# Global attention with its scores and projections as three f32r products, in a finer order of the stage

## The chip, the cores and the metric

One Trainium2 chip, eight cores. Each core runs the same program on its own two of the 16 sequences; nothing is exchanged between cores. The metric is the time of one execution on the device in microseconds, that of the slowest core. A core has five engines with queues of their own: TensorE (matrix products and transposes, into PSUM), VectorE, ScalarE, GpSimd and SyncE, which issues the DMA transfers. They wait for each other by semaphores alone.

## The reference, cut to what matters

```
x: (16, 512, 128) f32
x = x + attention(layernorm(x))        # the stage that is changed
x = x + two_layer_window_stack(layernorm(x))

attention: xn = layer_norm(x) * gamma + beta
           q, k, v = xn @ Wq, xn @ Wk, xn @ Wv       # 16 heads of 64
           att = q k^T / 8 + slope(head) * -|i - j|  # 512 x 512 per head
           out = softmax(att) @ v;  out @ Wo
```

Everything is f32.

## The kernel before, in words

The program has three parts: statistics of the first layer norm, the global attention (`global_attention`, changed), and a windowed stack of two layers (`windowed_stack`, not touched). In the stack, projections already run as three f32r products: an operand is split into a high part, rounded to f32r, and a low part, the difference, and high x high, high x low and low x high are added up in PSUM (L891 to L893).

The global attention handles 16 *pairs*: two sequences, eight pairs of heads each (`G = 16`, index `g`). Tokens lie transposed in `xnT` (128 features x 512 tokens). For a pair, queries and keys are one product each with 128 weight columns: two heads of 64, which then lie in the two halves of the 128 partitions. They are evicted from PSUM by ScalarE into `qT` and `kT` (L383, L390). For each of four query tiles of 128 rows (`q`), `scores(g, q)` (L227) makes two products, one per head, each out of its half of the partitions and into its own PSUM bank. VectorE adds the distance bias and takes the row maximum (`bias`, L478), ScalarE takes the exponential (`exponential`, L409) into `prob`. TensorE turns the probabilities in 128 x 128 transposes: `turn(g, k)` (L241) makes four for each head, for key tile `k`; ScalarE copies the even head's result to `PT` (`take_even`, L417), VectorE the odd head's (`take_odd`, L488). `mix(g, k)` (L253) multiplies with the values, one product per head, each into its half of the partitions of `o_ps`, over four key tiles. VectorE scales by the reciprocal sums (`scale_mixed`, L507), which go through DRAM (`r_rows`, `Rs`) on SyncE's queue. The output projection adds up pairs (`output_tokens`, L296, for the first sequence; `output_pair`, L306, for the second).

The order is written out by hand, one loop over `g` in each engine's block. TensorE's turn of the loop is: scores of the next pair, rows 0 and 1; mixing tiles 2 and 3 of the pair before; turn 0; queries of pair g+2; turn 1; a block of values; scores rows 2 and 3; mixing tiles 0 and 1; turn 2; keys of pair g+2; turn 3. Values of the next half sequence are made in pairs 0 to 11 only. The opening ahead of the loop handles pair 0's scores and the first values. Four PSUM banks hold scores, two the transposes (one per head), one the mixing, one everything else (`m_ps`).

While this stage runs, weights of the stack arrive on SyncE's queue, and ScalarE and VectorE split six thirds of them in pairs 9 to 14 (`split_high`, `split_low`, L1607 on); GpSimd only scales a table (`scale_rope`, L1619).

Of the kernel before, what the change touches and what calls it, by code (L numbers as in the profile page):

```python
# [97 lines left out]
def global_attention(nc, ctx, X, H, norm, mean, rstd, ident, dist, gb, wqkv, wo, loaded, side):  # L98
# [11 lines left out]
    SC_BANKS, BIASED, PTN, OTN = 4, 4, 3, 11  # L110
# [4 lines left out]
    xnT = sb("xnT", [P, NB, S])  # L115
    V = sb("V", [P, NT, NH * DH])
    qT = sb("qT", [P, 2, S])
    kT = sb("kT", [P, 2, S])
    biased = sb("biased", [P, BIASED, S])
    negmax = sb("negmax", [P, G * 8])  # L120
    prob = sb("prob", [P, 2, 8, S])
    sums = sb("sums", [P, G, 8])
# [3 lines left out]
    Rs = sb("Rs", [P, 2, S])  # L126
# [10 lines left out]
    xn_ready = sem("xn_ready")  # L137
    v_done = sem("v_done")
# [3 lines left out]
    q_copied = sem("q_copied")  # L142
    k_copied = sem("k_copied")
# [13 lines left out]
    x_added = sem("x_added")  # L157

# [11 lines left out]
    with nc.Block() as block:  # L170

        @block.gpsimd
        def _(pool):
            side.scale_rope(pool)

        @block.sync
        def _(sp):
            for g in range(G):

                sp.wait_ge(rinv_turned, g + 1)  # L180
                for i in range(P // BLK):
                    sp.dma_start(r_rows[g % 2, :, i * BLK:(i + 1) * BLK],
                                 rinvT[i * BLK:i * BLK + 2 * NT, g % 2, :]).then_inc(r_written, 16)
                sp.wait_ge(r_written, P // BLK * 16 * (g + 1))
                if g >= 2:

                    sp.wait_ge(out_scaled, g - 1)
                rows = r_rows[g % 2].rearrange("(h q) t -> h (q t)", h=2)
                for h in range(2):
                    sp.dma_start(Rs[h * DH:(h + 1) * DH, g % 2, :], rows[h:h + 1, :].broadcast_to([DH, S]))\  # L190
# [3 lines left out]
                if NPAIR <= g < NPAIR + 6:  # L194
                    side.third(sp, g - NPAIR)
# [6 lines left out]
        def _(pe):  # L202
# [6 lines left out]
            def project_queries(g, bank):  # L209
                seq, p = g // NPAIR, g % NPAIR  # L210
                pe.wait_ge(xn_ready, seq + 1)
                nc.tensor.matmul(bank, wqkv[:, p * P:(p + 1) * P], xnT[:, seq, :],
                                 start=True, stop=True).then_inc(q_done, 1)

            def project_keys(g, bank):
                seq, p = g // NPAIR, g % NPAIR
                c = NH * DH + p * P
                nc.tensor.matmul(bank, wqkv[:, c:c + P], xnT[:, seq, :], start=True, stop=True).then_inc(k_done, 1)

            def project_values(n, bank):  # L220
                seq, half, j = n // 8, n % 8 // NT, n % NT
                c = 2 * NH * DH + half * S
                pe.wait_ge(xn_ready, seq + 1)
                nc.tensor.matmul(bank, xnT[:, seq, j * P:(j + 1) * P], wqkv[:, c:c + S],
                                 start=True, stop=True).then_inc(v_done, 1)

            def scores(g, q):  # L227
                if g >= G:
                    return
                if q == 0:  # L230
                    pe.wait_ge(q_copied, g + 1)
                    pe.wait_ge(k_copied, g + 1)
                for h in range(2):
                    n = 8 * g + 2 * q + h
                    if n >= SC_BANKS:

                        pe.wait_ge(biased_done, n - SC_BANKS + 1)
                    nc.tensor.matmul(sc_ps[:, n % SC_BANKS, :], qT[ROWS[h], g % 2, q * P:(q + 1) * P],  # L238
                                     kT[ROWS[h], g % 2, :], start=True, stop=True).then_inc(score_done[h], 1)

            def turn(g, k):  # L241
                for h in range(2):
                    if k == 0:
                        pe.wait_ge(exp_done, 8 * g + 7 + h)
                    if NT * g + k >= 1:

                        pe.wait_ge(pt_copied[h], NT * g + k)
                    for q in range(NT):
                        ins = nc.tensor.transpose(pt_ps[:, h, q * P:(q + 1) * P],  # L249
                                                  prob[:, g % 2, NT * h + q, k * P:(k + 1) * P], ident[:])  # L250
                    ins.then_inc(turned[h], 1)

            def mix(g, k):  # L253
                if g < 0:
# [15 lines left out]
            def next_queries(g):  # L270
                if g + 2 >= G:
                    return

                if g == 2:
# [5 lines left out]
            def next_values(g):  # L280
# [3 lines left out]
                pe.wait_ge(q_copied, g + 3)  # L284
                project_values(value_slot(g), m_ps[:])

            def next_keys(g):
                if g + 2 >= G:
                    return

                pe.wait_ge(q_copied, g + 3)
# [4 lines left out]
            def output_tokens(g):  # L296

                q = lump_slot(g)
                pe.wait_ge(k_copied, g + 3)
# [26 lines left out]
            for q in range(NT):  # L326
                scores(0, q)
                if q == 0:
                    pe.wait_ge(q_copied, 2)
# [6 lines left out]
            for g in range(G):  # L336
                scores(g + 1, 0)
                scores(g + 1, 1)
                mix(g - 1, 2)
                mix(g - 1, 3)  # L340
                if g == 0:
                    pe.wait_ge(v_copied, NT)
                turn(g, 0)
                next_queries(g)
                turn(g, 1)
                next_values(g)
                if g == G - 1:
                    for p in range(5):
                        output_pair(p)

                scores(g + 1, 2)
                scores(g + 1, 3)
                if g == G - 1:
                    output_pair(5)
                mix(g, 0)
                mix(g, 1)
                turn(g, 2)
                next_keys(g)
                if g == G - 1:
                    output_pair(6)  # L360
                turn(g, 3)
                if g == 1:
                    pe.wait_ge(k_copied, g + 3)
                    turn_tokens(1)
                if lump_slot(g) is not None:
                    output_tokens(g)
            mix(G - 1, 2)
            mix(G - 1, 3)
# [3 lines left out]
        def _(act):  # L372
            def affine_tokens(seq):
                act.wait_ge(xT_ready, seq + 1)
                nc.scalar.activation(xnT[:, seq, :], m_ps[:], ACT.Identity, bias=gb[:, 1:2],
                                     scale=gb[:, 0:1]).then_inc(xn_ready, 1)

            def copy_queries(g, bank):
                if g >= G:
# [3 lines left out]
                nc.scalar.activation(qT[:, g % 2, :], bank, ACT.Copy, scale=dist[:, DW + p:DW + p + 1])\  # L383
                    .then_inc(q_copied, 1)

            def copy_keys(g):
# [3 lines left out]
                nc.scalar.activation(kT[:, g % 2, :], m_ps[:], ACT.Copy).then_inc(k_copied, 1)  # L390
# [9 lines left out]
            def exponential(g, q, h):  # L400
# [3 lines left out]
                act.wait_ge(biased_done, n + 1)  # L404
                if g >= 2 and q == 0:

                    act.wait_ge(turned[h], NT * (g - 1))
                i = NT * h + q
                nc.scalar.activation(prob[:, g % 2, i, :], biased[:, n % BIASED, :], ACT.Exp, bias=negmax[:, n:n + 1],  # L409
                                     scale=-1.0, accum_out=sums[:, g, i:i + 1]).then_inc(exp_done, 1)  # L410

            def take_even(g, k):
                n = NT * g + k
# [10 lines left out]
            copy_queries(0, pt_ps[:, 0, :])  # L424
            copy_queries(1, m_ps[:])
            copy_values(0, o_ps[:])
            exponential(0, 0, 0)
            copy_keys(1)
# [6 lines left out]
            for g in range(G):  # L435
                if g == 2:
                    affine_tokens(1)
                if 0 <= g - NPAIR - 1 < 6:
                    side.split_high(act, g - NPAIR - 1)
                for h in range(2):  # L440
                    exponential(g + 1, 0, h)
                exponential(g + 1, 1, 0)
                take_even(g, 0)
                exponential(g + 1, 1, 1)
                copy_queries(g + 2, m_ps[:])
                take_even(g, 1)

                if value_slot(g) is not None:
                    copy_values(value_slot(g), m_ps[:])
                for h in range(2):  # L450
                    exponential(g + 1, 2, h)
                exponential(g + 1, 3, 0)
                take_even(g, 2)
                exponential(g + 1, 3, 1)
                copy_keys(g + 2)
                take_even(g, 3)

        @block.vector
        def _(dve):
# [8 lines left out]
            def bias(g, q, h):  # L468
# [5 lines left out]
                if n >= BIASED:  # L474
# [6 lines left out]
                    accum_out=negmax[:, n:n + 1]).then_inc(biased_done, 1)  # L481

            def take_odd(g, k):
                n = NT * g + k
# [5 lines left out]
            def invert(g):  # L490
                dve.wait_ge(exp_done, 8 * (g + 1))
# [3 lines left out]
                nc.vector.reciprocal(rinv[:, g % 2, 0:2 * NT], sums[:, g, :]).then_inc(rinv_ready, 1)  # L495
# [3 lines left out]
            def scale_mixed(g):  # L499
                if g < 0:  # L500
# [6 lines left out]
                nc.vector.tensor_tensor(oT[:, g % OTN, :], o_ps[:], Rs[:, g % 2, :], ALU.mult).then_inc(out_scaled, 1)  # L507
# [6 lines left out]
            def stack_step(i):  # L514
# [9 lines left out]
            dve.wait_ge(k_done, 1)  # L524
            nc.vector.tensor_copy(kT[:, 0, :], pt_ps[:, 1, :]).then_inc(k_copied, 1)
            dve.wait_ge(loaded.dist, 16)
            for q in range(NT):
                for h in range(2):
                    bias(0, q, h)
            dve.wait_ge(rinv_zeroed, 1)  # L530
# [1195 lines left out]
```

## Time and profile before

| | us |
|---|---|
| median of 3 runs | 479.92 (478.89 to 480.62) |
| profiled execution | 478.58 |
| its span, slowest core | 476.8 |
| busy: TensorE, VectorE, ScalarE, GpSimd | 421.4, 338.4, 314.8, 143.5 |

The span runs from the first to the last instruction of the slowest core; the profiled execution has 1.8 us around it. The global attention takes it from about 10 us to 261 us, the windowed stack the rest. In the lines of a trace PE is TensorE's products, PEld its weight loads, DVE VectorE, ACT ScalarE, POOL GpSimd. An f32 product appears as two matmul instructions, an f32r product as one. In a timeline, a line gathers consecutive instructions of one kind; its duration reaches to the end of the last one, which overlaps the next line, so the cost of a block is read from its start to the next line's start.

### The profile page before, as it was taken

The numbers are of one execution on the slowest core, as the hardware profiler recorded it, in microseconds if no ns is written. First come the engines' busy times: TensorE is split into PE (matmuls) and PEld (weight loads), VectorE is DVE, ScalarE is ACT, GpSimd is POOL, SyncE is SP. The second block draws the span as 40 slices with busy tenths as digits, with TensorE's granted clock in tenths as the row PEclk, the third lists the DMA queues.
The fourth block names the chain that finished last, engine by engine and source line by source line (L and its number), as shares of the span: only waits on it lengthen the run. The fifth ranks groups of instructions, "written<-read, shape, count | busy, mean of one in ns | idle before, by whom it ended". The sixth has DMA issues, their size and how long they took to land. (4 is left out here: it accounts for less than half of the span.)

```text
span 476.8 us, 9477 instructions; the slowest of 8 cores (472.3 to 476.8 us)
## 1 busy us (share of the span) xinstructions
PE 421.4 (88%) x3032; PEld 261.9 (55%) x3032; DVE 338.4 (71%) x1193; ACT 314.8 (66%) x825; POOL 143.5 (30%) x133
## 2 busy tenths in 40 slices
PE   0999999999999999999998477869898999898766
PEld 0335445445445465545465255648676777777654
DVE  4267555666665655677752978888999999998741
ACT  1687667667767565757741356857988889897631
POOL 0000004000000000000000558777778787787300
PEclk9999999999999999999999568897999999999987
DMA  7102322112111011101100021020101202020010
GB/s 214 50 3 76 76 59 49 39 27 53 34 27 44 14 35 44 46 14 33 45 24 22 1 45 24 7 51 13 34 20 29 52 7 56 3 45 19 7 34 22
DMA packets 22017, 17.87 MB, mean 37 GB/s; under 512 B 11300, under 2 KB 16336, under 8 KB 21968
## 3 DMA queue, kind: packets, MB, share of 16 engines
q1 hardware_dynamic: 21968, 17.26, 14.2%
q8 instruction: 25, 0.41, 0.3%
q14 instruction: 24, 0.20, 0.2%
HBM read 11.94 MB, written 0.59 MB: 26 GB/s over the span
## 5 line engine op out<-in xcount | busy, mean ns | idle before, releaser
L409 ACT ACTIVATE prob<-biased,negmax 128x512 f32<-128x512 f32 x128 | 91.3, 714 | 46.2 <-DVE negmax L478 45.9
L478 DVE CUSTOM_DVE_ANT_0 biased<-sc_ps,dist 128x512 f32<-128x512 f32 x128 | 81.1, 687 | 36.3 <-PE sc_ps L238 36.3
L249 PEld LDWEIGHTS pt_ps<-ident,prob 128*128 128x128 f32 x512 | 57.0, 141 | 43.3 <-issue 22.3
L488 DVE COPY PT<-pt_ps 128x512 f32<-128x512 f32 x64 | 44.2, 691 | 49.8 <-PE pt_ps L249 49.8
L249 PE MATMUL pt_ps<-ident,prob 128*128 128x128 f32 x512 | 68.7, 277 | 1.3 <-ACT PT L417 1.3
L238 PE MATMUL sc_ps<-kT,qT 64*128 64x512 f32 x256 | 64.7, 617 | 0.0
L266 PE MATMUL o_ps<-PT,V 128*64 128x512 f32 x256 | 62.2, 605 | 0.0
L1187 ACT ACTIVATE w_prob<-w_biased,w_negmax 128x128 f32<-128x128 f32 x128 | 49.9, 397 | 16.1 <-DVE w_negmax L1297 16.1
L786 POOL MEMSET w_kT<- 128x512 f32 x1 | 0.5, 524 | 185.3 <-POOLq L170 185.3
L417 ACT ACTIVATE PT<-pt_ps 128x512 f32<-128x512 f32 x64 | 38.0, 594 | 22.2 <-PE pt_ps L249 22.1
L841 POOL TENSOR_TENSOR w_prob<-w_prob,w_rinv 128x512 f32<-128x512 f32 x32 | 36.3, 1133 | 41.4 <-DVE w_rinv L1306 41.4
L238 PEld LDWEIGHTS sc_ps<-kT,qT 64*128 64x128 f32 x256 | 22.1, 186 | 30.0 <-issue 26.2
L266 PEld LDWEIGHTS o_ps<-PT,V 128*64 128x64 f32 x256 | 15.4, 136 | 41.0 <-issue 39.4
L1297 DVE CUSTOM_DVE_ANT_0 w_biased<-w_s_ps,mask 128x128 f32<-128x128 f32 x128 | 29.2, 284 | 3.6 <-PE w_s_ps L986 3.4
L1624 POOL TENSOR_TENSOR l_rope<-l_rope,l_scl 128x256 f32<-128x256 f32 x8 | 5.6, 734 | 70.4 <-DMA l_scl<-in_L_ffn_k_scale_dram 70.4
L1187 ACT ACTIVATION_READ_ACCUMULATOR w_prob<-w_biased,w_negmax 128x1 f32 x128 | 24.9, 195 | 0.0
L409 ACT ACTIVATION_READ_ACCUMULATOR prob<-biased,negmax 128x1 f32 x128 | 24.1, 188 | 0.0
L998 PE MATMUL w_pt_ps<-ident,w_prob 128*128 128x128 f32 x128 | 21.1, 290 | 3.2 <-POOL w_prob L841 3.1
L1085 PE MATMUL w_x_ps<-l_w,w_hid 128*128 128x128 f32 (+1 forms) x96 | 13.9, 299 | 10.4 <-issue 7.1
L1285 DVE COPY w_PT<-w_pt_ps 128x512 f32<-128x512 f32 x32 | 21.8, 681 | 1.5 <-PE w_pt_ps L998 1.5
L805 POOL TENSOR_TENSOR w_k_cos<-w_k_raw,l_rope 128x512 f32<-128x512 f32 x16 | 20.9, 1306 | 3.2 <-ACT w_k_raw L1155 3.1
L820 POOL TENSOR_TENSOR w_q_raw<-w_q_cos,w_q_sin 128x512 f32<-128x512 f32 x16 | 20.4, 1276 | 1.8 <-DVE w_q_sin L1316 1.3
(156 smaller groups left out, 875.6 us busy)
## 6 DMA issues: line engine op xcount, KB each, us to landing
Rs<-r_rows SPq DMA_DIRECT2D x32, 128.0 KB, 3.0
w_V_even<-w_V SPq DMA_DIRECT2D x28, 128.0 KB, 2.3
thirds<-in_L_ffn_wqkv_dram SPq DMA_DIRECT2D x6, 256.0 KB, 3.4
r_rows<-rinvT SPq DMA_DIRECT2D x64, 1.0 KB
l_rope<-in_c_rope_dram SPq DMA_DIRECT2D x2, 512.0 KB, 5.3
l_w<-in_L_ffn_w_dram SPq DMA_DIRECT2D x2, 341.0 KB
X<-in_x_dram SPq DMA_DIRECT2D x2, 256.0 KB, 3.8
wqkv<-in_L_attn_Wq_dram SPq DMA_DIRECT2D x1, 512.0 KB, 5.2
```

The lines of the kernel that those rows point to most:

```text
L238: nc.tensor.matmul(sc_ps[:, n % SC_BANKS, :], qT[ROWS[h], g % 2, q * P:(q + 1) * P], kT[ROWS[h], g % 2, :], start=True, stop=True).then_in ...
L249: ins = nc.tensor.transpose(pt_ps[:, h, q * P:(q + 1) * P], prob[:, g % 2, NT * h + q, k * P:(k + 1) * P], ident[:])
L266: ins = nc.tensor.matmul(o_ps[ROWS[h], :], V[:, k, c:c + DH], PT[:, h, n % PTN, :], start=(k == 0), stop=(k == NT - 1))
L409: nc.scalar.activation(prob[:, g % 2, i, :], biased[:, n % BIASED, :], ACT.Exp, bias=negmax[:, n:n + 1], scale=-1.0, accum_out=sums[:, g, ...
L417: nc.scalar.activation(PT[:, 0, n % PTN, :], pt_ps[:, 0, :], ACT.Copy).then_inc(pt_copied[0], 1)
L478: nc.vector.tensor_tensor_reduce(out=biased[:, n % BIASED, :], in0=sc_ps[:, n % SC_BANKS, :], in1=dist[:, c:c + S], scale=slope(head), sca ...
L488: nc.vector.tensor_copy(PT[:, 1, n % PTN, :], pt_ps[:, 1, :]).then_inc(pt_copied[1], 1)
L841: nc.gpsimd.tensor_tensor(prob[:, n % 2, h], prob[:, n % 2, h], rinv[:, n % 2, h, :].rearrange("p (h o) -> p h o", o=1) .broadcast_to([P, ...
L998: ins = nc.tensor.transpose(pt_ps[:, p * P:(p + 1) * P], prob[:, n % 2, h, p, :], ident[:])
L1187: nc.scalar.activation(prob[:, n % 2, h, p, :], biased[:, n % 2, h, p, :], ACT.Exp, bias=negmax[:, n % 2, h, p:p + 1], scale=-1.0, accum_o ...
L1285: nc.vector.tensor_copy(PT[:, n % 2, h], pt_ps[:].rearrange("p (c t) -> p c t", c=FPAIR))\
L1297: nc.vector.tensor_tensor_reduce(out=biased[:, n % 2, h, p, :], in0=s_ps[:, h, p * P:(p + 1) * P], in1=mask[:, min(j, 1), :], scale=-1.0, ...
```

## The change

- Operands of scores and projections are kept as a high part (f32r) and a low part: `xh`, `xl` (tokens), `wh`, `wl` (weights), `qh`, `ql`, `kh`, `kl`. A product is three f32r products. Projections of pairs 0 and 1 and the first four value blocks stay whole in f32.
- GpSimd splits the tokens of each sequence and the weights, the weights in eight pieces.
- ScalarE evicts the high part of queries and keys; VectorE subtracts it from PSUM for the low part.
- The weights now lie in the buffer of `prob` for odd pairs; the first exponential of pair 1 waits until GpSimd has split them all. `xnT` holds one sequence, `Rs` one pair, `biased` three tiles (four before).
- The loops of TensorE, ScalarE and VectorE are ordered anew, in smaller steps.

The core of the diff, statements joined on a line, without most waits and small helpers:

```diff
+SPLITS = ((HALF, S), (C + HALF, C + S), (2 * C + S, 3 * C), (S, C), (C + S, 2 * C),
+          (0, HALF), (C, C + HALF), (2 * C, 2 * C + S))
...
 # GpSimd
+split_normed(0); split_weights(0); split_weights(1)
+for i in range(2, 5): split_weights(i)          # behind loaded.wv
+split_weights(5); split_weights(6)              # behind q_done, k_done of pairs 0 and 1
+split_weights(7); split_normed(1)               # behind the first four value blocks
 side.scale_rope(pool)
...
+def split_weights(i):
+    a, z = SPLITS[i]
+    nc.gpsimd.tensor_copy(wh[:, a:z], wqkv[:, a:z]).then_inc(w_high, 1)
+    pool.wait_ge(w_high, i + 1)
+    nc.gpsimd.tensor_tensor(wl[:, a:z], wqkv[:, a:z], wh[:, a:z].bitcast(F32),
+                            ALU.subtract).then_inc(w_low, 1)
...
 # SyncE, in the loop over g
-if g >= 2: sp.wait_ge(out_scaled, g - 1)
+if g >= 1: sp.wait_ge(out_scaled, g)
...
 # TensorE
+nc.tensor.matmul(bank, wh[:, c:c + P], xh[:, seq, :], start=True, stop=False)
+nc.tensor.matmul(bank, wh[:, c:c + P], xl[:, seq, :], start=False, stop=False)
+return nc.tensor.matmul(bank, wl[:, c:c + P], xh[:, seq, :], start=False, stop=True)
...
+for i, (a, b) in enumerate(((qh, kh), (qh, kl), (ql, kh))):      # scores(g, q)
+    for h in range(2):
+        n = 8 * g + 2 * q + h
+        if i == 0 and n >= SC_BANKS:
+            pe.wait_ge(biased_done, n - SC_BANKS + 1)
+        ins = nc.tensor.matmul(sc_ps[:, n % SC_BANKS, :], a[ROWS[h], g % 2, q * P:(q + 1) * P],
+                               b[ROWS[h], g % 2, :], start=(i == 0), stop=(i == 2))
...
+for K in range(0, 17):
+    turn(K - 1, 2, 1)                 # turn(g, k, h): one head
+    if K - 1 == 1: turn_tokens(1)
+    output_tokens(K - 1)
+    if K - 1 == G - 1: output_pair(6)
+    mix(K - 1, 1); turn(K - 1, 3, 0); turn(K - 1, 3, 1)
+    next_scores(K + 1, 0); next_queries(K); next_scores(K + 1, 1)
+    mix(K - 1, 2)
+    if K == G - 1: output_pair(0) ... output_pair(5)
+    turn(K, 0, 0); turn(K, 0, 1); mix(K - 1, 3)
+    next_values(K)
+    next_scores(K + 1, 2); next_scores(K + 1, 3)
+    next_keys(K)
+    turn(K, 1, 0); turn(K, 1, 1); mix(K, 0); turn(K, 2, 0)
...
 # ScalarE: exponential(g, q, h)
+if g == 1 and n == 8: act.wait_ge(w_low, len(SPLITS))
...
+for K in range(0, 17):
+    take_even(K - 1, 2); next_exponential(K, 3, 0); split_weights(K - 2)
+    take_even(K - 1, 3); next_exponential(K, 3, 1)
+    if K == 2: affine_tokens(1)
+    copy_next_queries(K); next_exponential(K + 1, 0, 0)
+    take_even(K, 0); next_exponential(K + 1, 0, 1)
+    next_values(K); next_exponential(K + 1, 1, 0); next_exponential(K + 1, 1, 1)
+    copy_next_keys(K); take_even(K, 1)
+    next_exponential(K + 1, 2, 0); next_exponential(K + 1, 2, 1)
...
 # VectorE
+for K in range(0, 17):
+    add_tokens(K - 1); take_odd(K - 1, 3); stack_step(K - 1, 3)
+    next_bias(K + 1, 0, 0); next_bias(K + 1, 0, 1); split_weights(K - 2)
+    lower_next_queries(K)
+    next_bias(K + 1, 1, 0); next_bias(K + 1, 1, 1)
+    invert(K); take_odd(K, 0); stack_step(K, 0)
+    if K == 0: normalise(1)
+    scale_mixed(K - 1)
+    next_bias(K + 1, 2, 0); next_bias(K + 1, 2, 1); take_odd(K, 1); stack_step(K, 1)
+    lower_next_keys(K); next_bias(K + 1, 3, 0); take_odd(K, 2); stack_step(K, 2)
+    next_bias(K + 1, 3, 1)
```

Low parts are made by `lower_queries` (a scalar_tensor_tensor: bank times scale minus high) and `lower_keys` (a tensor_tensor subtraction), both out of PSUM. The opening ahead of the loops is as before, but ScalarE now also evicts pair 0's keys, and VectorE makes three low parts there for queries 0, keys 0 and queries 1, and a fourth (keys 1) behind the first two biases.

## Rows read from the trace of the kernel before

**Rows 1.** The page, part 1: busy time, share of the span and instructions of each engine.

```profile
PE 421.4 (88%) x3032; PEld 261.9 (55%) x3032; DVE 338.4 (71%) x1193; ACT 314.8 (66%) x825; POOL 143.5 (30%) x133
```

**Rows 2.** Windows, one period: length, busy time (instructions) by engine, clock, DMA share, GB/s.

```profile
101.20:115.33 14.13, 14.13 (x73) 6.78 (x71) 8.85 (x23) 9.92 (x24) 0.00 (x0) 1.00 0.23 46
```

**Rows 3.** TensorE's timeline, the same period: start, duration, engine, line, operation, count.

```profile
101.20 1.09 PE L249 MATMUL pt_ps<-ident,prob 128*128 128x128 f32 x8
102.14 1.02 PE L212 MATMUL m_ps<-xnT,wqkv 128*128 128x512 f32 x2
103.00 1.04 PE L249 MATMUL pt_ps<-ident,prob 128*128 128x128 f32 x8
103.94 1.12 PE L224 MATMUL m_ps<-wqkv,xnT 128*128 128x512 f32 x2
105.00 1.99 PE L238 MATMUL sc_ps<-kT,qT 64*128 64x512 f32 x8
106.91 1.94 PE L266 MATMUL o_ps<-PT,V 128*64 128x512 f32 x8
108.78 1.09 PE L249 MATMUL pt_ps<-ident,prob 128*128 128x128 f32 x8
...
110.57 1.04 PE L249 MATMUL pt_ps<-ident,prob 128*128 128x128 f32 x8
111.54 1.99 PE L238 MATMUL sc_ps<-kT,qT 64*128 64x512 f32 x8
```

**Rows 4.** Timeline of all engines, the opening of the stage.

```profile
11.74 0.78 ACT L375 ACTIVATE xnT<-m_ps,gb 128x512 f32<-128x512 f32 x1 [2.50 <-PE m_ps L206]
...
23.42 1.13 PE L238 MATMUL sc_ps<-kT,qT 64*128 64x512 f32 x4
...
24.48 1.12 PE L224 MATMUL pt_ps<-wqkv,xnT 128*128 128x512 f32 x2
...
28.15 0.70 ACT L409 ACTIVATE prob<-biased,negmax 128x512 f32<-128x512 f32 x1
...
29.12 1.09 PE L249 MATMUL pt_ps<-ident,prob 128*128 128x128 f32 x8
...
40.48 1.99 PE L238 MATMUL sc_ps<-kT,qT 64*128 64x512 f32 x8
```

**Rows 5.** TensorE's timeline in the later stage, an f32r product of three passes.

```profile
340.56 0.50 PE L891 MATMUL w_k_ps<-l_wqkv_high,w_hT_high 128*128 128x512 f32 x1
340.89 0.40 PE L892 MATMUL w_k_ps<-l_wqkv_low,w_hT_high 128*128 128x512 f32 x1
341.13 0.39 PE L893 MATMUL w_k_ps<-l_wqkv_high,w_hT_low 128*128 128x512 f32 x1
341.45 0.34 PE L1019 MATMUL w_o_ps<-w_PT,w_V_even 128*64 128x64 f32 x4
```

**Rows 6.** TensorE's timeline, a period without values and the last pairs.

```profile
208.43 1.02 PE L212 MATMUL m_ps<-xnT,wqkv 128*128 128x512 f32 x2
...
221.52 1.02 PE L212 MATMUL m_ps<-xnT,wqkv 128*128 128x512 f32 x2
...
233.67 1.09 PE L249 MATMUL pt_ps<-ident,prob 128*128 128x128 f32 x8
235.02 1.19 PE L249 MATMUL pt_ps<-ident,prob 128*128 128x128 f32 x8 [0.25 <-ACT PT L417]
```

**Rows 7.** The page, part 5, VectorE: busy us, mean ns of one, idle before.

```profile
L478 DVE CUSTOM_DVE_ANT_0 biased<-sc_ps,dist 128x512 f32<-128x512 f32 x128 | 81.1, 687 | 36.3 <-PE sc_ps L238 36.3
```

**Rows 8.** GpSimd's groups by line, then line 1624 (duration ns min/median/max, starts).

```profile
L805 POOL TENSOR_TENSOR w_k_cos<-w_k_raw,l_rope 128x512 f32<-128x512 f32 x16 | 20.9, 1306 | 3.2 <-ACT w_k_raw L1155 3.1
...
L786 POOL MEMSET w_kT<- 128x512 f32 x1 | 0.5, 524 | 185.3 <-POOLq L170 185.3
...
L1624 POOL TENSOR_TENSOR l_rope<-l_rope,l_scl x8: 730/734/740, 70.8 to 75.6; 128x256 f32<-128x256 f32 x8
L1624 POOLq MODIFY_POOL_CONFIG  x2: 11/11/11, 10.0 to 10.0; - x2
```

More of the change, by code:

```diff
@@ L230, in scores @@
                 if q == 0:
[L231 to L251, printed above, removed]
+                    pe.wait_ge(q_low, g + 1)
@@ new lines, in turn @@
+            def turn(g, k, h):
+                if not 0 <= g < G:
+                    return
+                if g == 0 and k == 0:
+                    pe.wait_ge(v_copied, NT)
+                if k == 0:
+                    pe.wait_ge(exp_done, 8 * g + 7 + h)
+                if NT * g + k >= 1:
+                    pe.wait_ge(pt_copied[h], NT * g + k)
+                for q in range(NT):
+                    ins = nc.tensor.transpose(pt_ps[:, h, q * P:(q + 1) * P],
+                                              prob[:, g % 2, NT * h + q, k * P:(k + 1) * P], ident[:])
+                ins.then_inc(turned[h], 1)
@@ L253, in mix, with next_scores @@
+            def next_scores(g, q):
+                if 1 <= g < G:
+                    scores(g, q)
             def mix(g, k):
-                if g < 0:
+                if not 0 <= g < G:
                     return
@@ L334, in _ @@
                     project_values(q + 1, pt_ps[:, q % 2, :])
[L336 to L348, printed above, removed]
-                        output_pair(p)
[L351 to L368, printed above, removed]
+            for K in range(0, 17):
+                turn(K - 1, 2, 1)
+                if K - 1 == 1:
+                    pe.wait_ge(k_low, 4)
+                    turn_tokens(1)
+                output_tokens(K - 1)
+                if K - 1 == G - 1:
+                    output_pair(6)
+                mix(K - 1, 1)
+                turn(K - 1, 3, 0)
+                turn(K - 1, 3, 1)
+                next_scores(K + 1, 0)
+                next_queries(K)
+                next_scores(K + 1, 1)
+                mix(K - 1, 2)
+                if K == G - 1:
+                    for p in range(6):
+                        output_pair(p)
+                turn(K, 0, 0)
+                turn(K, 0, 1)
+                mix(K - 1, 3)
+                next_values(K)
+                next_scores(K + 1, 2)
+                next_scores(K + 1, 3)
+                next_keys(K)
+                turn(K, 1, 0)
+                turn(K, 1, 1)
+                mix(K, 0)
+                turn(K, 2, 0)
             output_pair(NPAIR - 1)
@@ L433, in _ @@
                     exponential(0, q, h)
-            for g in range(G):
-                if g == 2:
-                    affine_tokens(1)
[L438 to L456, printed above, removed]
+            for K in range(0, 17):
+                take_even(K - 1, 2)
+                next_exponential(K, 3, 0)
+                split_weights(K - 2)
+                take_even(K - 1, 3)
+                next_exponential(K, 3, 1)
+                if K == 2:
+                    affine_tokens(1)
+                copy_next_queries(K)
+                next_exponential(K + 1, 0, 0)
+                take_even(K, 0)
+                next_exponential(K + 1, 0, 1)
+                next_values(K)
+                next_exponential(K + 1, 1, 0)
+                next_exponential(K + 1, 1, 1)
+                copy_next_keys(K)
+                take_even(K, 1)
+                next_exponential(K + 1, 2, 0)
+                next_exponential(K + 1, 2, 1)
         @block.vector
@@ L490, in invert @@
             def invert(g):
+                if not 0 <= g < G:
+                    return
                 dve.wait_ge(exp_done, 8 * (g + 1))
```

263 lines of the change are left out of this document (186 added, 77 removed).

## Prediction

> **What bounds the kernel now.** I read the page's busy times first, then the windows, then TensorE's timeline block by block. TensorE is the busiest engine of the page [rows 1]; the stage that the change touches runs from about 12 us to about 261 us. The window of one whole period of its loop shows TensorE busy for all 14.13 of 14.13 us at granted clock 1.00 (the 2.4 GHz level), VectorE for 8.85 and ScalarE for 9.92 [rows 2]. So in this stage a wait of VectorE or ScalarE costs nothing, and a change is worth what it takes off TensorE's sequence. That sequence is a chain of blocks, and the time from the start of one to the start of the next repeats to 0.01 us from period to period [rows 3].
>
> **What a block costs.** A score block of two query rows takes 105.00 to 106.91 = 1.91 us [rows 3]; a block of one row in the opening takes 23.42 to 24.48 = 1.06 [rows 4]. The second row therefore costs 0.86 (two f32 passes of 0.43, both heads side by side in the two halves of the array), and the block as such about 0.20. A mixing block of two key tiles takes 1.87 (106.91 to 108.78): two times 0.86 and 0.15 for the block. A query or key projection takes 0.86 (102.14 to 103.00), a value projection 1.06 including its change to the scores. Eight transposes take 0.87 (102.14 is 0.94 after 101.20): 0.06 more behind a mixing block, and 0.10 more where the next block uses the array in parts (110.57 to 111.54 = 0.97) [rows 3].
>
> The f32r pass stands in the later stage of this same kernel, at the same clock: 0.24 us from start to start inside a product (340.89 to 341.13; 0.22 to 0.24 over the others of that stretch, I take 0.23), 0.33 for the first pass behind a block that used the array in parts, 0.32 for the last pass ahead of one, so 0.89 for a product of three passes between two such blocks (340.56 to 341.45) [rows 5].
>
> **The change, part by part.** (1) *Scores.* Three f32r passes replace two f32 ones. If both heads still run side by side, a row costs 0.69 instead of 0.86. But the new order no longer has two blocks of two rows in each period; it has one, two, and a single row: S0, then the query projection, then S1, later S2 and S3 together. With 0.20 for each block that is 0.89 + 0.89 + 1.58 = 3.36, where 2 x 1.91 = 3.82 stood. (2) *Projections.* Query and value blocks now stand between blocks that use the array in parts: 0.89 each by rows 5. The key block goes before transposes: 0.33 + 0.23 + 0.23 = 0.79. Sum 2.57, where 0.86 + 0.86 + 1.06 = 2.78 stood. (3) *Mixing* is not made cheaper, and its four key tiles are now four blocks: 4 x (0.86 + 0.15) = 4.04, where 3.74 stood. (4) *Transposes.* Three of the four blocks lie between blocks in parts, 0.87 + 0.06 + 0.10 = 1.03, the fourth behind the keys, 0.97: 4.06, where 3.79 stood. The period of after is 3.36 + 2.57 + 4.04 + 4.06 = 14.03 us against 14.13: the passes save 1.2 us, and the finer order hands nearly all of it back. Without values (pairs 12 and on) it is 13.14 against 221.52 - 208.43 = 13.09 [rows 6]. Eleven periods with values give -1.1, two without +0.1.
>
> The Trainium skill speaks against the new order too: by "TensorEngine Tiling (Array Packing)", Key Properties, changing the tiling mode drains the engine. Here the rows give the 0.15 to 0.20 us of a block in parts as its price; if every change were free, as the passes alone would suggest, the sum would be that of the first rival below.
>
> (5) *VectorE and ScalarE* get two subtractions of 128x512 in each period (low parts of queries and keys). No f32r subtraction out of PSUM stands in the stage; the nearest row is the bias, 687 ns for the same shape, also out of PSUM [rows 7]. 8.85 + 1.38 = 10.2 us of VectorE, ScalarE unchanged near 9.9, both under 14.0. Their bounds are 0.3 us (an eviction cannot be free) and 1.4 us (double the row) each; at the upper end VectorE has 11.7 and still has room. I went through the new queues in order once. The narrowest places are the third transpose pair, which needs VectorE's copy of the pair before: transposes end at 1.03, the copy can start 0.2 later and ends at 1.9, TensorE comes back at 2.6. Three instead of four biased buffers make a bias wait for the exponential three before it; that one ends 0.5 us or more ahead everywhere. The single buffer of reciprocal rows still leaves SyncE most of a period for its two transfers. I cost these at nothing; cover gone, the fourth rival has the price.
>
> (6) *GpSimd.* The first exponential of pair 1 now waits until all weights are split, as its buffer holds them. GpSimd starts when the tokens are ready, 11.74 + 0.78 = 12.5 [rows 4], and has nine pieces, each a copy to f32r and a subtraction: five of 512 columns, four of 256. Subtractions: 1.3 us at 512 and 0.73 at 256 by rows. A copy has no row; below it lies the memset of 128x512, 0.52, above it two times the 0.73 us of 256 columns, 1.47 [rows 8]. I take 0.6, near the memset, since a copy has one input where the subtraction has two. Sum 5 x 1.9 + 4 x 1.08 = 13.8, and 18 hand-overs of 0.1 us (an estimate from the gaps of GpSimd's rows) 1.8: the weights are split at about 28.1. The last exponential of pair 0 ends at 28.9 [rows 4] and the query copy follows; ScalarE comes to the waiting instruction at 29.2 to 29.5. So nothing is paid; with all 18 at 1.47 or 0.73 it is 12.5 + 20.5 + 1.8 = 34.8, some 5.6 us late, and behind ScalarE's wait stand the copies that TensorE's transposes need.
>
> The skill's "GPSIMD Engine Reference", Engine selection, calls one-input work roughly line-rate; by that the copy would be nearer the memset, and the sum the same.
>
> (7) *Opening.* Before, the first scores of pair 2 start at 40.48, after 11.36 us from the first transposes at 29.12. Pair 0 is paced there by ScalarE (two exponentials and a copy in each 2.1 us), so it ends about where it did; transposes can start at 28.4. The query projection of pair 2 now lies ahead of them in idle time. What follows: T0 0.93, 0.8 waiting for the low part of the query, values 0.89, S2 and S3 1.58, keys 0.79, T1 0.97, mixing 1.01, T2 1.03, mixing 1.01, T3 1.03 = 10.0. Scores at 38.4: -2.1 us. (8) *Second sequence.* Its normalised tokens are made on ScalarE behind two exponentials, and the query block of that round comes for them some 1.0 us early: +1.0, once. (9) *End.* From the scores of pair 15 on, the output products and the last wait stay. Scores save 2 x 0.33 = 0.7. Eight single mixing blocks stand for four double ones: +0.4 (the last double stays). Transposes cost 0.1 more in their blocks, but three times one transposition no longer stands straight behind another and waits for its copy, 233.67 to 235.02 where a block takes 0.93 [rows 6]: 3 x 0.42 = 1.3 saved. Sum: -1.4 us (-0.66 + 0.44 + 0.1 - 1.26).
>
> All parts: -2.1 - 1.1 + 0.1 + 1.0 - 1.4 = -3.5 us. The profiled execution took 478.58 us (span 476.8), so 475.1. The median of the runs lies 1.34 above that execution: **476.4 us**.
>
> **Rivals.** *First: changes of mode cost less in the new order* (loads of weights drawn ahead). Without the cost of the seven added ones, 0.17 us each by rows 3, a period is 1.2 us shorter, 13 periods 15.6: 461. For it: inside a product the weight loads are hidden wholly. Against: the blocks in parts show their 0.15 to 0.20 without exception. Chance 0.15. *Second: the two heads' f32r passes do not run side by side.* No row shows f32r in half of the array's rows; all f32r rows use 128. Then a row costs six passes, 1.38, and a period 2.8 us more, fifteen periods 41: 517. It decides early: above 0.25 us for the pass of both heads (3.5 us over 180 passes is 0.02) the gain is gone. Against: f32 has the two heads side by side, or the second row of rows 3 could not cost 0.86 for four passes of 0.43. Chance 0.1. *Third: GpSimd is late.* Each us past 29.2 stops ScalarE and then TensorE for one: 2 us gives 478.4, 5.6 gives 482.0, slower than before; it passes zero at 3.5. For it: the copy has no row, nor has a first use of GpSimd soon after its set-up. Against: the nearest rows end in time. Chance 0.15.
>
> The skill has a rule that would do this ("GPSIMD Engine Reference", Instruction dispatch: the first call of a freshly loaded kernel pays about 6 us without a visible instruction). Counted from the engine's set-up at 10.0 us, the splits would start at 16.0, 3.5 us later and end 2.4 too late, an estimate from that page: 478.8. In this trace the set-up lies 60 us ahead of the first use [rows 8], so no row shows it.
>
> *Fourth: the new order leaves waits of 0.3 us in each period*, for the copies of transposed probabilities behind VectorE's subtractions: 13 x 0.3 = 3.9, 480.3. Against: the slack above. Chance 0.1.
>
> **How the numbers follow.** The forecast has 0.5, with its own range 473.5 to 479.5. Less than 0.3% (1.4 us) a measurement of this kernel can't tell from no change. Faster: three quarters of the forecast, all of the first rival, a little of the third: 0.55. Slower: the second, a third of the third, half of the fourth: 0.20. The same: 0.25. The range 466 to 484 leaves out the second rival and half of the first, 0.18.
>
> **What will show it.** Start to start: single score rows 0.89 and a double 1.58 (second rival: 1.58 and 2.96); mixing singles 1.01; a period of 14.0 without idle TensorE. GpSimd's last weight subtraction ends before 29 us, and ScalarE's first exponential of pair 1 doesn't wait for it. A period under 13 or over 15 us, or more than 0.3 us of idle TensorE in one, makes the prediction wrong.

## Result and the profile after

| | before | after |
|---|---|---|
| median of four runs each, us | 479.55 (478.89 to 480.62) | 474.44 (473.22 to 476.10) |
| ratio, 95% interval | | 0.9892 [0.9858, 0.9926] |
| profiled execution, us | 478.58 | 473.22 |
| its span, slowest core, us | 476.8 | 471.4 |

Faster by 5.1 us (1.1%); the interval allows 3.5 to 6.8. The forecast was 476.4. Where a kernel below was executed more than once, executions in which one die (four of the cores) had a lower granted clock are left out; there is one, 483.82 us, of the run with the passes ordered by head.

The page of after, part 1 (busy time, share of the span, instructions). It answers [rows 1]: TensorE falls by 4.8 us, VectorE, with its 32 subtractions, rises by 18.6.

```profile
PE 416.6 (88%) x3200; PEld 274.7 (58%) x3200; DVE 357.0 (76%) x1224; ACT 312.4 (66%) x826; POOL 159.1 (34%) x153
```

One period with values, as a window of after (length; busy time and instructions of PE, PEld, DVE, ACT and POOL; clock, DMA share, GB/s), against [rows 2]. TensorE is still busy throughout and still at granted clock 1.00. The period has become 14.04 instead of 14.13 us, VectorE has 10.06 instead of 8.85.

```profile
102.10:116.14 14.04, 14.04 (x84) 7.78 (x82) 10.06 (x25) 9.76 (x23) 0.00 (x0) 1.00 0.19 45
```

TensorE's timeline in that period (start, duration, engine, line, operation, count), against [rows 3]. From start to start: a double score block takes 102.99 to 104.58 = 1.59, a single one 110.42 to 111.31 = 0.89, the query projection 111.31 to 112.20 = 0.89, the key projection 104.58 to 105.38 = 0.80. Transposes take 0.97 behind the keys and 1.02 between blocks in parts (107.36 to 108.38), a mixing block of one key tile 1.01 (106.35 to 107.36).

```profile
102.99 0.50 PE L307 MATMUL sc_ps<-kh,qh 64*128 64x512 f32 x2
...
104.58 0.50 PE L275 MATMUL m_ps<-xh,wh 128*128 128x512 f32 x1
...
105.38 1.03 PE L323 MATMUL pt_ps<-ident,prob 128*128 128x128 f32 x8
106.35 1.08 PE L344 MATMUL o_ps<-PT,V 128*64 128x512 f32 x4
107.36 1.09 PE L323 MATMUL pt_ps<-ident,prob 128*128 128x128 f32 x8
108.38 1.08 PE L344 MATMUL o_ps<-PT,V 128*64 128x512 f32 x4
...
110.42 0.50 PE L307 MATMUL sc_ps<-kh,qh 64*128 64x512 f32 x2
...
111.31 0.50 PE L275 MATMUL m_ps<-xh,wh 128*128 128x512 f32 x1
...
112.20 0.50 PE L307 MATMUL sc_ps<-kh,qh 64*128 64x512 f32 x2
```

TensorE's waits from the first transposes to the end of the stage, without those of the stack's first products (what waited, for whom; us in total, times, longest). No wait belongs to the periods: the 0.9 is the last output product, which before had too, the 0.8 is pair 4's query projection, once, and the 0.2 is in the opening.

```profile
...
PE sc_ps L394 <- DVE oT L653: 0.9, 1, 0.9
PE m_ps L275 <- issue: 0.8, 1, 0.8
PE m_ps L289 <- DVE ql L594: 0.2, 1, 0.2
```

The opening in after's timeline: GpSimd begins at 13.00 and has its last piece behind a wait for the values; its last weight subtraction ends at 26.85 + 1.30 = 28.15, and the exponential that waits for it starts at 29.75, straight behind ScalarE's work, without a wait. Scores of pair 2 start 9.61 us after the first transposes, where 11.36 stood [rows 4].

```profile
13.00 0.61 POOL L202 CAST xh<-xnT 128x512 fp32r<-128x512 f32 x1 [12.56 <-DMA prob<-in_L_attn_Wk_dram]
...
26.16 0.61 POOL L195 CAST wh<-prob 128x512 fp32r<-128x512 f32 x1 [0.88 <-PE pt_ps L285]
26.85 1.30 POOL L197 TENSOR_TENSOR wl<-prob,wh 128x512 fp32r<-128x512 f32 x1
...
29.18 0.67 ACT L465 ACTIVATE qh<-m_ps,dist 128x512 fp32r<-128x512 f32 x1
...
29.39 1.09 PE L323 MATMUL pt_ps<-ident,prob 128*128 128x128 f32 x8
...
29.75 0.71 ACT L495 ACTIVATE prob<-biased,negmax 128x512 f32<-128x512 f32 x1
...
39.00 0.50 PE L307 MATMUL sc_ps<-kh,qh 64*128 64x512 f32 x2
```

Stretch by stretch, read from the starts of the same blocks in all eight cores (medians, us):

| from | to | before | after | change | predicted |
|---|---|---|---|---|---|
| first projection | first transposes | 16.65 | 16.20 | -0.45 | -0.7 |
| first transposes | scores of pair 2 | 11.36 | 9.59 | -1.77 | -1.4 |
| scores of pair 2 | scores of pair 4 | 28.71 | 29.32 | +0.61 | +0.8 |
| scores of pair 4 | scores of pair 15 | 160.69 | 159.74 | -0.95 | -0.8 |
| scores of pair 15 | first product of the stack | 31.85 | 30.66 | -1.19 | -1.4 |
| first product of the stack | end of the core | 211.90 | 212.30 | +0.40 | 0 |

The changed stage gained 3.7 us where 3.5 were forecast. The remaining 1.4 us between that and the 5.1 of the medians don't lie in it; they lie mainly in which core is the slowest, below.

### The profile page after: what moved, and what is told of

Same layout as the page of the kernel before. It is cut to its first block and busy times, and to the rows that moved or that the text cites. A ratio compares the mean times of both kernels' runs of the same rounds, so it can differ in the third digit from the quotient of the medians.

```text
span 471.4 us, 9924 instructions; the slowest of 8 cores (468.9 to 471.4 us)
## 1 busy us (share of the span) xinstructions
PE 416.6 (88%) x3200; PEld 274.7 (58%) x3200; DVE 357.0 (76%) x1224; ACT 312.4 (66%) x826; POOL 159.1 (34%) x153
## 5 line engine op out<-in xcount | busy, mean ns | idle before, releaser
L584 DVE CUSTOM_DVE_ANT_0 biased<-sc_ps,dist 128x512 f32<-128x512 f32 x128 | 84.0, 686 | 15.5 <-PE sc_ps L307 12.7
L323 PEld LDWEIGHTS pt_ps<-ident,prob 128*128 128x128 f32 x512 | 56.0, 141 | 40.7 <-ACT PT L525 21.9
L344 PE MATMUL o_ps<-PT,V 128*64 128x512 f32 x256 | 68.9, 617 | 0.0
L307 PE MATMUL sc_ps<-kh,qh 64*128 64x512 f32 x128 | 30.3, 469 | 0.0
L307 PE MATMUL sc_ps<-kl,qh 64*128 64x512 f32 x128 | 25.2, 391 | 0.0
L307 PE MATMUL sc_ps<-kh,ql 64*128 64x512 f32 x128 | 25.1, 389 | 0.0
L307 PEld LDWEIGHTS sc_ps<-kh,qh 64*128 64x128 f32 x128 | 11.9, 183 | 18.0 <-issue 9.5
```

Of the source, the lines that this page charges most:

```text
L307: ins = nc.tensor.matmul(sc_ps[:, n % SC_BANKS, :], a[ROWS[h], g % 2, q * P:(q + 1) * P], b[ROWS[h], g % 2, :], start=(i == 0), stop=(i == 2))
L323: ins = nc.tensor.transpose(pt_ps[:, h, q * P:(q + 1) * P], prob[:, g % 2, NT * h + q, k * P:(k + 1) * P], ident[:])
L344: ins = nc.tensor.matmul(o_ps[ROWS[h], :], V[:, k, c:c + DH], PT[:, h, n % PTN, :], start=(k == 0), stop=(k == NT - 1))
L584: nc.vector.tensor_tensor_reduce(out=biased[:, n % BIASED, :], in0=sc_ps[:, n % SC_BANKS, :], in1=dist[:, c:c + S], scale=slope(head), sca ...
```

## Experiments

### A coarse order again, with the new products

```diff
-next_scores(K + 1, 0); next_queries(K); next_scores(K + 1, 1)
-mix(K - 1, 2); turn(K, 0, 0); turn(K, 0, 1); mix(K - 1, 3)
-next_values(K); next_scores(K + 1, 2); next_scores(K + 1, 3)
+next_scores(g + 1, 0); next_scores(g + 1, 1); mix(g - 1, 2); mix(g - 1, 3)
+turn(g, 0); next_queries(g); turn(g, 1)
+next_scores(g + 1, 2); next_scores(g + 1, 3); next_keys(g); mix(g, 0); mix(g, 1)
+turn(g, 2); next_values(g); turn(g, 3)
 # without the rest of the loop; mixing tiles elsewhere in the last pairs;
 # ScalarE and VectorE ordered to match
```

Blocks are those of before, but not their places: keys and values have changed places, so that the keys stand between scores and mixing.

> The three f32r passes and the GpSimd splits of the new kernel, but the order of the stage put back to the coarse one: scores of two rows, then two mixing tiles, each as one block. Theory (TensorE is the bound and each block pays 0.15 to 0.20 us for its change of mode): two double scores of 1.58 us, two double mixing blocks of 1.87, transposes 0.93 + 0.97 + 0.93 + 0.97, projections 0.71 + 0.89 + 0.71 make a period of 13.0 us, where the new order takes 14.04; over 13 periods 13 us less, minus about 1 us of stall in the opening: 460 to 465 us, ratio to the kernel before 0.96 to 0.97. Rival (the new order is needed to feed the engines: the low parts on VectorE and three biased buffers starve TensorE in the coarse order): TensorE waits 1 us or more in each period, the period stays at 14 us or above, 474 us or more.

Measured: 467.77 us, ratio to the kernel before 0.9758 [0.9729, 0.9787]. A period as a window, and TensorE's waits in the stage:

```profile
58.60:71.60 13.00, 13.00 (x82) 8.05 (x81) 10.01 (x25) 9.55 (x24) 4.04 (x6) 1.00 0.20 55
```

```profile
PE pt_ps L323 <- DVE PT L645: 1.7, 2, 0.9
...
PE pt_ps L323 <- ACT PT L538: 0.9, 1, 0.9
PE sc_ps L396 <- DVE oT L666: 0.9, 1, 0.9
PE m_ps L289 <- DVE kl L615: 0.3, 1, 0.3
```

The period is the 13.00 us that the block prices gave, without idle TensorE, so the rival falls: nothing in the new products needs the finer order inside a period. The total lies 3 us above the upper end of what was expected, from the two ends of the stage. Scores of pair 2 start 27.10 us after the first projection (25.80 in after), as the second transposes wait 0.9 for ScalarE's copy and a value block 0.3 for the low part of the keys; and from the scores of pair 15 it is 32.85 to the stack (30.66), where transposes stand behind transposes again and wait twice for VectorE's copy (the 1.7). The stage took 236.69 us from first projection to stack, 8.84 less than after, not 12; the stack, untouched, took 1.9 us more than in the run of after (214.24 against 212.30, medians of eight cores).

### The new order with whole f32 products

```diff
-for i, (a, b) in enumerate(((qh, kh), (qh, kl), (ql, kh))):
-    for h in range(2): nc.tensor.matmul(sc, a, b, start=(i == 0), stop=(i == 2))
+for h in range(2): nc.tensor.matmul(sc, qh.bitcast(F32), kh.bitcast(F32), start=True, stop=True)
 # the projections likewise
```

> The new order and the new splits, but each product as one f32 product of the high parts alone (the products with the low parts are left out). Theory (the order alone costs about 1.1 us a period, the passes give 1.2 back): single scores 1.06 us and a double 1.92, projections 1.06 + 1.06 + 0.94, period 14.04 + 1.17 = 15.2 us, about 490 us in all (487 to 493), ratio to the kernel before 1.02. Rival (the finer order costs TensorE nothing): period 14.1 us and 478 to 480 us, no change from the kernel before.

Measured: 492.42 us, ratio 1.0284 [1.0261, 1.0306]. The window of one period:

```profile
102.30:117.48 15.18, 15.18 (x71) 6.47 (x70) 10.18 (x26) 9.75 (x23) 0.00 (x0) 1.00 0.19 42
```

Each time in this table is a window of one period with values:

| period, us | coarse | finer order | cost of the order |
|---|---|---|---|
| f32 products | 14.13 (before) | 15.18 | +1.05 |
| three f32r products | 13.00 (first experiment) | 14.04 | +1.04 |
| gain of the passes | -1.13 | -1.14 | |

Two steps change one thing alone: the order with f32 products, +1.05, and the passes in the finer order, -1.14. So the passes are worth 1.1 us a period and the order takes 1.05 of it back. The 13.00 is less clean, as keys and values have changed places there: the keys stand between scores and mixing, which gives the order one change of mode more than that of before. Before's own order would be some 0.1 us shorter with the new products, an estimate from this run's blocks (values between two transposes 0.79, keys between scores and mixing 0.89) that no run tests. That the lines of the table agree to 0.01 us is therefore partly chance.

### One change of mode fewer

```diff
 next_scores(K + 1, 0)
-next_queries(K)
 next_scores(K + 1, 1)
+next_queries(K)
```

> The new kernel with one change of mode fewer in each period: the query projection goes behind the first two score rows, which then make one block. Theory (a block in parts costs 0.20 us as such): the two rows take 1.58 instead of 0.89 + 0.89, the projection 0.89 as before, the period 14.04 - 0.20 = 13.84 us, about 472 us. Rival (the price of the finer order comes from elsewhere, as from the projections' first passes): period 14.04 and 474 us.

Measured: 472.33 us in one execution. The window of one period:

```profile
100.68:114.54 13.86, 13.86 (x84) 7.85 (x83) 9.98 (x26) 9.76 (x23) 0.00 (x0) 1.00 0.20 46
```

Two score rows in one block save 0.18 us of the period, near the 0.20 expected, with the same number of matmuls (84) in it. The finer order has seven changes of mode more than that of before; at its 1.05 us (with f32 products) that is 0.15 for each. So its cost is the number of its blocks.

### GpSimd made late

```diff
 pool.wait_ge(w_high, i + 1)
+for r in range(3 if i == 7 else 0):      # 5 in the second run; its semaphore left out
+    nc.gpsimd.tensor_tensor(wl[:, a:z], wqkv[:, a:z], wh[:, a:z].bitcast(F32), ALU.subtract)
 nc.gpsimd.tensor_tensor(wl[:, a:z], wqkv[:, a:z], wh[:, a:z].bitcast(F32), ALU.subtract)
```

> The new kernel, with the last subtraction of GpSimd's weight pieces made four times instead of once, so that the weights are split at about 32.3 us instead of 28.15. Theory (third rival's price: ScalarE's first exponential of pair 1 comes to its wait at 29.75, and each us that GpSimd is later than that costs one): that exponential starts about 2.5 us later, the first scores of pair 2 and the stage's end too, 474.4 + 2.5 = 476.9 us. Alternative (slack behind ScalarE absorbs it): first scores of pair 2 less than 1 us later and 474 to 475 us.

Measured: 477.11 us, ratio 0.9959 [0.9941, 0.9977]. In core 1, ScalarE's exponential and TensorE's second head of the fourth score row, which waits for the bias behind that exponential (in brackets the idle time before, and its releaser):

```profile
30.59 0.72 ACT L500 ACTIVATE prob<-biased,negmax 128x512 f32<-128x512 f32 x1 [2.47 <-POOL wl L202]
```

```profile
32.30 0.49 PE L312 MATMUL sc_ps<-kh,qh 64*128 64x512 f32 x1 [1.26 <-DVE negmax L589]
```

ScalarE waits 2.47 us; from the first transposes to the scores of pair 2 it takes 11.38 instead of 9.59 us (medians of eight cores): 1.79 of the 2.47 reach TensorE, 0.7 lie in slack behind ScalarE. From there on to the end of the stage the times are those of after (219.73 us in both). The total came out near the 476.9 expected, but only partly by that mechanism: the stack took 1.5 us more than in the run of after (213.8 against 212.3). A slope can't be told from one point, hence a second run with two more subtractions.

> The new kernel with the last subtraction of the weight pieces made six times, so that ScalarE waits some 5.2 us where it waited 2.5 with four. Two readings of that run, in which 1.8 of 2.5 us reached TensorE: the first 0.7 us are slack behind ScalarE, and from there each us costs one: from the first transposes to the first scores of pair 2 9.6 + 4.5 = 14.1 us. Or each us costs 0.72: 9.6 + 3.75 = 13.35 us.

Measured: 478.72 us in one execution, and 16.23 us from the first transposes to the scores of pair 2. Both readings fall: 5.14 us of waiting cost 6.64. Core 1, ScalarE and TensorE as above, then windows of the stretch (the granted clock is the third number from the end):

```profile
33.51 0.72 ACT L500 ACTIVATE prob<-biased,negmax 128x512 f32<-128x512 f32 x1 [5.14 <-POOL wl L202]
```

```profile
35.22 0.79 PE L312 MATMUL sc_ps<-kh,qh 64*128 64x512 f32 x1 [3.93 <-DVE negmax L589]
...
36.80 0.79 PE L280 MATMUL m_ps<-xh,wh 128*128 128x512 f32 x1
...
38.24 1.91 PE L328 MATMUL pt_ps<-ident,prob 128*128 128x128 f32 x8
40.08 1.14 PE L349 MATMUL o_ps<-PT,V 128*64 128x512 f32 x4
```

```profile
28.00:32.00 4.00, 3.11 (x18) 1.94 (x18) 1.42 (x5) 0.37 (x1) 3.77 (x4) 1.00 0.00 0
32.00:34.00 2.00, 0.00 (x0) 0.00 (x0) 0.00 (x0) 0.49 (x1) 1.34 (x2) 0.86 0.00 0
34.00:36.00 2.00, 0.78 (x4) 0.68 (x5) 1.50 (x5) 2.00 (x7) 0.00 (x0) 0.50 0.00 0
...
38.00:40.00 2.00, 2.00 (x10) 1.55 (x8) 0.34 (x2) 1.26 (x3) 0.00 (x0) 0.50 0.05 22
40.00:42.00 2.00, 2.00 (x13) 1.11 (x12) 1.81 (x3) 1.50 (x5) 0.00 (x0) 0.94 0.48 169
```

TensorE idles 3.93 us, the granted clock falls from 1.00 to 0.50 (1.2 GHz), and the first blocks behind the wait run at that level: the rest of the scores takes 35.22 to 36.80 = 1.58 (0.90 in the run above), the key projection 36.80 to 38.24 = 1.44 (0.80 in after), the transposes behind it 1.84 (0.97). Their 0.68 + 0.64 + 0.87 are the missing 2.2 us: 5.14 - 0.7 slack + 2.2 = 6.64. With the 1.26 us of idle time in the run above the clock stayed at 1.00, as that run's window shows:

```profile
32.00:34.00 2.00, 1.70 (x9) 1.11 (x10) 1.97 (x9) 2.00 (x6) 0.00 (x0) 1.00 0.01 1
```

### The passes ordered by head

```diff
-for i, (a, b) in enumerate(((qh, kh), (qh, kl), (ql, kh))):
-    for h in range(2):
+for h in range(2):
+    for i, (a, b) in enumerate(((qh, kh), (qh, kl), (ql, kh))):
         nc.tensor.matmul(sc[h], a[ROWS[h]], b[ROWS[h]], start=(i == 0), stop=(i == 2))
```

> The new kernel, with the six passes of a score row ordered by head: three of the first head, then three of the second, instead of head by head in turn. Theory (TensorE takes instructions in order and only two neighbours in different row halves run side by side): five slots of 0.23 us instead of three, a single row 0.89 + 0.46 = 1.35 us and a double 1.58 + 0.69 = 2.27, period 15.65, about 498 us. Rival a (each half of the array has its own queue, the order doesn't matter): 0.89 and 474 us. Rival b (no overlap at all): 1.58 a single row, period 16.8, about 514 us.

Measured: 474.89 us in the profiled execution, and a stage of 245.48 us from first projection to stack (after 245.53). My theory of two neighbours falls, and the time is that of rival a: the order of the heads doesn't matter. That each half of the array has a queue of its own is rival a's reading, which this fits and doesn't prove. TensorE's timeline of a double score block:

```profile
102.25 0.51 PE L307 MATMUL sc_ps<-kh,qh 64*128 64x512 f32 x2
102.58 0.40 PE L307 MATMUL sc_ps<-kl,qh 64*128 64x512 f32 x2
...
103.05 0.40 PE L307 MATMUL sc_ps<-kh,qh 64*128 64x512 f32 x2
...
103.84 0.50 PE L275 MATMUL m_ps<-xh,wh 128*128 128x512 f32 x1
```

"x2" on the first line are the first passes of both heads, 0.01 us apart, though in the program two passes of the first head stand between them (the trace has starts alone; that the compiled order is the program's is assumed). The block takes 1.59 us, as in after.

### The second sequence's tokens earlier

```diff
 take_even(K - 1, 2); next_exponential(K, 3, 0); split_weights(K - 2)
+if K == 2: affine_tokens(1)
 take_even(K - 1, 3); next_exponential(K, 3, 1)
-if K == 2: affine_tokens(1)
```

> The new kernel, with ScalarE making the second sequence's normalised tokens one copy and one exponential earlier. Theory (the one wait of 0.8 us on TensorE in front of pair 4's query projection is for these tokens, behind work in ScalarE's queue): the wait goes, the time from the first scores of pair 3 to those of pair 4 falls from 14.85 to 14.05 us, the whole by 0.8 us. Rival (the wait moves to the next consumer): that time stays at 14.8.

Measured: from the scores of pair 3 to those of pair 4 14.04 us in the median of eight cores (14.84 in after). TensorE's timeline of after, then of the experiment, at pair 4's query projection: the stretch from the last pass of the scores to the projection is 1.18 us in the first and 0.33 in the second, the time of a pass.

```profile
54.03 0.40 PE L307 MATMUL sc_ps<-kh,ql 64*128 64x512 f32 x2
...
55.21 0.47 PE L275 MATMUL m_ps<-xh,wh 128*128 128x512 f32 x1 [0.78 <-issue]
```

```profile
51.90 0.40 PE L307 MATMUL sc_ps<-kh,ql 64*128 64x512 f32 x2
52.23 0.50 PE L275 MATMUL m_ps<-xh,wh 128*128 128x512 f32 x1
```

The wait is gone and does not come back elsewhere: up to the scores of pair 15 the stretches are those of after. The one execution took 476.14 us, not less than after; its stage is 1.1 us shorter (244.45 us), and its slowest core (474.3 us, the others 467.6 to 471.7) lost the gain in the stack.

### The better of both orders

Rounds of pairs 1 to 13 in the coarse order of the first experiment, those of pairs 0, 14 and 15 in the order of after.

```diff
+def fine(g): ...                    # one round in the order of after, on each engine
 for g in range(G):
+    if g == 0 or g >= G - 2:
+        fine(g)
+        continue
     next_scores(g + 1, 0); next_scores(g + 1, 1); mix(g - 1, 2); mix(g - 1, 3) ...
```

> The coarse order for pairs 1 to 13 and the order of the new kernel where it was faster: for pair 0 (first scores of pair 2 at 25.8 us after the first projection, where the coarse order has 27.1) and for pairs 14 and 15 (30.7 us from the first scores of pair 15 to the next stage, where it has 32.8). Theory (block prices add, and waits stay where they were): 1.3 + 2.2 = 3.5 us less than the coarse order, 464 us, ratio to the kernel before 0.968. Rival (the seams between the two orders cost what the ends save): 467 to 469 us, no gain on the coarse order.

Measured: 463.96 us, ratio to the kernel before 0.9701 [0.9669, 0.9732]. It beats both kernels, the changed one by 9 us by the ratios and 10.5 by the medians. The timeline of its opening and of its end:

```profile
28.47 1.10 PE L323 MATMUL pt_ps<-ident,prob 128*128 128x128 f32 x8
...
38.09 0.50 PE L307 MATMUL sc_ps<-kh,qh 64*128 64x512 f32 x2
```

```profile
214.84 0.50 PE L307 MATMUL sc_ps<-kh,qh 64*128 64x512 f32 x2
...
245.50 0.30 PE L1113 MATMUL w_o_ps<-ident,H 128*128 128x128 f32 x1 [0.88 <-PEq L188]
```

9.62 us from the transposes to the scores of pair 2 and 30.66 from those of pair 15 to the stack, both as in after; the periods between are those of the first experiment. The stage takes 233.11 us where the coarse order throughout took 236.69: 3.6 us less, 3.5 expected. No cost of the seams shows.

## Why the prediction came out as it did

**The blocks.** All were priced from rows of before, and all came within 0.01 us: 0.89 for a single row, 1.58 forecast and 1.59 measured for a double, 0.89 for query and value, 0.79 and 0.80 for the key, 1.01 for a mixing tile, 1.03 and 1.02 for transposes. Period 14.03 against 14.04, without values 13.14 both. The reading "the passes save 1.2 us, and the finer order hands nearly all of it back" was an argument there; the two steps that change one thing alone now show it, with 1.14 and 1.05. The first rival (changes of mode nearly free, 461 us) fell with it: a block in parts keeps its price in the new order. The Trainium skill ("TensorEngine Tiling (Array Packing)", Key Properties) says that a change of tiling mode drains the engine; the 0.18 us saved by one change fewer agree with it.

**The second rival** (heads not side by side) fell with the 0.89 of a single row.

**VectorE and ScalarE.** A low part of queries took 0.75 us and one of keys 0.68, where 0.69 was taken for both; a period has 10.06 us of VectorE where 10.2 was forecast. No wait of the fourth rival's kind appeared in any period.

**GpSimd.** The copy with no row of its own took 0.61 us at 512 columns and 0.40 at 256, where 0.6 and 0.35 were taken. The end came at 28.15 against 28.1, and that is luck in part: GpSimd began at 13.00 and not at 12.5, as in this core it waited for the load of the weights; its 18 instructions took 14.0 (13.8 forecast); the hand-overs came to 0.3 in all, not 1.8; and the last piece waited 0.88 for the values, which the sum didn't have. The waiting exponential came at 29.75, a little later than the 29.2 to 29.5 of the prediction. What failed is the third rival's price, "each us past 29.2 stops ScalarE and then TensorE for one". At 2.47 us of wait it is 1.79, at 5.14 it is 6.64: first some slack, then the clock on top. That rival's "5.6 us late gives 482.0" was therefore too low: by its own rule 5.14 us cost 5.14. GpSimd's set-up (from the view of the first subtraction's line: duration in ns min/median/max, starts in us) stands at 13.6 us, and the first subtraction starts at 13.7:

```profile
L204 POOLq MODIFY_POOL_CONFIG  x2: 11/11/11, 13.6 to 13.6; - x2
L204 POOL TENSOR_TENSOR xl<-xnT,xh x2: 1263/1274/1285, 13.7 to 55.9; 128x512 fp32r<-128x512 f32 x2
```

The Trainium skill ("GPSIMD Engine Reference", Instruction dispatch) has the first call to a freshly loaded kernel pay about 6 us. Here the subtraction starts 0.1 us behind the set-up, so nothing of the kind is paid; whether this set-up loads anything, no run shows.

**Opening, second sequence, end.** The opening was forecast at -2.1 and gave -2.2, with two misses that nearly cancel: 0.45 was saved instead of 0.7 ahead of the first transposes, and 1.77 instead of 1.4 behind them. The second is the wait for the low part of the query, taken as 0.8: values start 1.30 us behind the transposes (29.39 to 30.69), where 0.93 + 0.8 was forecast. The wait for the second sequence's tokens was taken as 1.0 and measured 0.8, and the experiment shows whose it is. The end was taken as -1.4 and gave -1.19.

**The total.** The stage's terms sum to -3.7. The medians differ by 5.1, and the profiled executions by 5.4. The rest was not forecast. By the mean over the eight cores the profiled executions differ by 4.0 (474.0 and 470.0), so most of it lies in which core is the slowest. In the profiled execution of before, core 5 takes 476.8 us and core 0 472.3, with the same program. Windows of the first 45 us of the stack, core 5 and then core 0:

```profile
261.00:306.00 45.00, 30.70 (x220) 22.28 (x221) 38.22 (x148) 23.39 (x74) 30.39 (x28) 0.70 0.08 19
```

```profile
261.00:306.00 45.00, 30.84 (x268) 21.93 (x269) 40.79 (x166) 27.22 (x88) 33.34 (x31) 0.85 0.09 21
```

The same busy time holds 220 products in one and 268 in the other, at granted clock 0.70 and 0.85. By medians over the cores the stack is no shorter in after (the table's last line), and over all kernels here it took 211.9 to 214.5 us without a change to its code. So 3.7 us, at the lower end of the interval, is what the change is shown to give in its stage. Over all executions on record the means over the cores differ by 4.6 (474.8 and 470.2); what lies between, and why a core gets the low clock at the stack's start, wasn't tried and stays open.

## What to carry to other kernels

Where one engine is busy throughout a period, price an edit to its sequence per block, with the block's neighbours: cheaper passes and more blocks are two separate terms, and here the second took back nine tenths of the first (1.05 of 1.14 us). Test a new inner product and a new order apart; an order that helps where engines wait (opening, end) can be kept there alone. A wait on the busiest engine can cost more than its length: price a long one with the clock it comes back at. And check a sum's terms one by one even where the sum is right, as here two of them hit by misses that cancelled.

## What the runs showed of the hardware

Two things I had not expected. First, the passes of the two halves of the array's rows didn't follow program order between each other: the second head's first pass starts 0.01 us after the first head's, ahead of two passes that stand before it in the program, and the block is as fast as with the heads in turn. The Trainium skill ("TensorE: Matmul & The Clock Gate", Part 3, The mechanism) has matmuls in strict order, without reordering; in this case, across row halves, the rows differ, and they decide. Second, what a wait cost grew faster than the wait: with 1.26 us of idle TensorE the granted clock stayed at 1.00, and with 3.93 us it fell to 0.50 and was there for the next 5 us of work, 2.2 us on top.
